# Layer 0's convolution at seven points, the filter's row transform in one-pass products, the last block's tokens in rows of eight

## The chip, the cores and the metric

One Trainium2 chip, all eight cores. Each core runs the same program on one image of the batch of eight, so nothing is exchanged between cores. The metric is the device time in microseconds of the slowest core. Engines are named as in the profile: PE is TensorE (PEld its weight loads), DVE is VectorE, ACT is ScalarE, POOL is GpSimd, SP issues DMAs.

## The reference

Four layers work on x of 8 x 96 x 56 x 56. Cut to what the change touches:

```python
# layer 0: attention over a 7x7 window, whose logits come from a 7x7 convolution of q and k
qk = concat([(q * scale).reshape(B * nh, hd, H, W), k.reshape(B * nh, hd, H, W)], axis=1)   # nh=3, hd=32
attn = conv_general_dilated(qk, w_dm, window_strides=(1, 1), padding=[(3, 3), (3, 3)]) + b_dm
attn = softmax(attn.reshape(B, nh, 49, H, W) + bias_table, axis=2)
out = sum(v_window * attn); x = x + w_proj @ out + b_proj
# layer 1: clustering (not touched)
# layer 2: a filter over the 56*56 tokens, in frequency space, with 192 channels; then a quantised FFN
h = relu(bn(x @ w1)); X = fft(h, axis=1); X' = relu(X * (r + i j) + (rb, ib)); y = ifft(X').real @ w2
y = W2 q(relu(W1 q(x) + b1)) + b2        # inputs rounded to 5 exponent, 2 mantissa bits; sums to 5, 10
# layer 3: attention without softmax over all tokens (one 96x96 matrix), then the same FFN
```

## The kernel before

**Layer 0.** For each of three heads, `queries` makes q and k (four chunks of 7 row pairs, 16 matmul instructions), ScalarE copies them into `qk` (`placed`, line 588; each copy 64 partitions by 392), and the convolution runs along x as a short filter: columns are split by their position modulo 4 and combined, so that 7 taps over 56 columns become 17 products over 14 columns (`FILTERS`, line 262, in 3 groups of 3 members). VectorE makes the inputs of the products (`streams`, line 704): differences of neighbouring columns, each split into a float32r high part (a cast) and a low part (a subtraction). The weights are split in the same way (`short_taps`, line 693), from sums of the raw taps (`FIRST_SUMS` on VectorE, `LATER_SUMS` on GpSimd). TensorE does high x high, low x high and high x low, 4 products in the row direction (`NJ`) for each short tap: 12 matmuls of 392 columns a tap (`convolve`, line 497). The results are combined on VectorE into `logit` (`phases_out`, line 744), where the phases of a column group lie 4 floats apart; ScalarE copies the member that is shared (`base_out`).

After a head's last product, `turn` transposes the logits on TensorE (lines 520 to 532), VectorE subtracts the maximum (`shift`), ScalarE takes exp, VectorE normalises. The probabilities go to DRAM and back as a band matrix (SP), and `gather` (26 matmuls, 52 instructions) multiplies the values. Each head's work from `turn` on comes in two steps. The band tile is one for both steps, so the load for a step waits for the gather of the step before. In the last head the last two groups are convolved in halves (196 columns).

The order of all this is written out by `layer0_order` (line 286); every engine walks the same list and picks its part. It has a stage `late_weights`, in which VectorE prepares the weights of the later layers. A product's result goes to one of eight PSUM banks in turn, and `take`, `full` and `moved` wait for a bank to be free, filled and read.

**Filter block (layer 2).** For each of seven chunks of 8 columns: `up` (16 matmuls), VectorE applies relu and a diagonal to `hid` (line 1653), `dft1` transforms the rows with `f1` (line 1546, three float32 products of 512 columns, two instructions each), ScalarE copies to `rowf` (line 1617), SP stores. Then all is loaded back by columns (`colin`), `dft2` and the inverse follow. TensorE goes up(n+1), dft1(n).

**The last block.** `late_layers` walks seven chunks of 448 tokens through inverse rows (`inv2`, line 1796), `add` (line 1953), norm, FFN (`round1`, `bias1`, three casts to fp8, `ff2`), norm, and then through layer 3 (`attend`, `place` at line 1963, norm, FFN). A chunk of layer 2 is 8 columns of 56 rows, a chunk of layer 3 is 8 rows of 56. The order comes from the tables `LAG_2` and `LAG_3`, which the change leaves alone. Of the three casts one is on each of GpSimd (line 1783), ScalarE (line 1929) and VectorE (line 1994).

## Time and profile before

| | us |
|---|---|
| three runs | 510.49, 537.32, 512.6; median 512.6 |
| the profiled execution | 510.93 |
| span of its slowest core, from first to last instruction | 509.1 |
| spans of the eight cores | 500.4 to 509.1 |

| engine | busy us | share of the span | instructions |
|---|---|---|---|
| TensorE matmul | 457.6 | 90% | 2837 |
| weight loads | 351.3 | 69% | 2837 |
| VectorE | 289.8 | 57% | 600 |
| ScalarE | 158.3 | 31% | 323 |
| GpSimd | 55.8 | 11% | 42 |

Matmuls overlap each other, so TensorE's busy share says little of how near it is to its limit: what counts is how far one instruction starts behind the one before, and where it stands idle. In the rows further below a wait stands in brackets with what ended it. Layer 0 takes the first 219 us or so of the span, layer 1 reaches to about 331, the filter block to about 426, the last block to the end.

### The profile page before, as it was taken

Reading aid. Unit: us, or ns where it says so; the run is one execution under the profiler, and the core shown is the slowest. Engines: PE = TensorE matmul, PEld = TensorE weight load, DVE = VectorE, ACT = ScalarE, POOL = GpSimd, SP = SyncE. Lnnn points to the kernel's source line nnn. Section 1 sums busy time; section 2 is a strip of 40 time slices with the busy share of each in tenths; the row PEclk is TensorE's granted clock in tenths of the full one; section 3 lists DMA queues with packets and bytes.
Section 4 is the critical chain, followed back from the end, with each engine's and each line's share of the span. In section 5 each row is a group of like instructions: output and inputs, shape, how many; then the busy total and the mean of one; then the engine's idle time right before and its main releaser. Section 6 shows DMA issues by size and latency. Waiting matters only on the chain. (4 is left out here: it accounts for less than half of the span.)

```text
span 509.1 us, 7459 instructions; the slowest of 8 cores (500.4 to 509.1 us)
## 1 busy us (share of the span) xinstructions
PE 457.6 (90%) x2837; PEld 351.3 (69%) x2837; DVE 289.8 (57%) x600; ACT 158.3 (31%) x323; POOL 55.8 (11%) x42
## 2 busy tenths in 40 slices
PE   1899998999999978689999899799989998879983
PEld 1598787777797954344878576586669996759551
DVE  3799799963693634065223414644314431997797
ACT  3520302121210212023711112413402230796395
POOL 7200403000000000006220000040000000120011
PEclk9789998999999998899958899789999999999998
DMA  8900000535035554217990071003377742000002
GB/s 219 308 17 0 1 0 1 135 112 118 1 98 149 148 153 116 70 54 200 283 315 2 1 157 34 1 28 160 137 219 160 151 92 68 2 1 3 0 15 82
DMA packets 33291, 48.50 MB, mean 95 GB/s; under 512 B 5512, under 2 KB 29032, under 8 KB 32424
## 3 DMA queue, kind: packets, MB, share of 16 engines
q1 hardware_dynamic: 32232, 46.78, 33.0%
q10 hardware_dynamic: 1024, 1.25, 0.8%
...
## 5 line engine op out<-in xcount | busy, mean ns | idle before, releaser
L514 PE MATMUL psum<-stream_high,wconv_high 128*98 128x392 f32 (+1 forms) x248 | 81.2, 327 | 0.0
L514 PE MATMUL psum<-stream_low,wconv_high 128*98 128x392 f32 (+1 forms) x248 | 80.2, 324 | 0.0
L514 PE MATMUL psum<-stream_high,wconv_low 128*98 128x392 f32 (+1 forms) x248 | 80.1, 323 | 0.0
L162 PE MATMUL psum<-small_consts 128*128 128x320 f32 x186 | 59.6, 467 | 13.1 <-DMA small_consts<-small_in 10.7
L162 PEld LDWEIGHTS psum<-small_consts 128*128 128x128 f32 x186 | 35.6, 201 | 29.3 <-DMA small_consts<-small_in 10.7
L555 PE MATMUL psum<-band,vt 112*32 112x336 f32 (+6 forms) x312 | 40.4, 642 | 7.1 <-DMA band<-image 7.1
L514 PEld LDWEIGHTS psum<-stream_high,wconv_high 128*98 128x98 f32 x248 | 41.6, 168 | 6.1 <-issue 2.2
L514 PEld LDWEIGHTS psum<-stream_high,wconv_low 128*98 128x98 f32 x248 | 41.6, 168 | 4.0
L514 PEld LDWEIGHTS psum<-stream_low,wconv_high 128*98 128x98 f32 x248 | 41.7, 168 | 3.8
L555 PEld LDWEIGHTS psum<-band,vt 112*32 112x32 f32 x312 | 22.3, 131 | 24.4 <-issue 21.3
L761 DVE TENSOR_TENSOR logit<-psum,logit 98x392 f32<-98x392 f32 (+1 forms) x16 | 11.6, 725 | 31.7 <-PE psum L514 31.4
L1653 DVE SCALAR_TENSOR_TENSOR hid<-psum,small_consts 128x384 f32<-128x384 f32 x28 | 15.6, 557 | 21.6 <-PE psum L1533 20.0
L1783 POOL CAST hq<-act 128x448 fp8e5<-128x448 f16 x14 | 10.1, 721 | 156.0 <-DVE act L1987 125.4
L621 ACT ACTIVATE xn<-psum 32x392 f32<-32x392 f32 x24 | 11.7, 489 | 46.6 <-PE psum L555 46.2
L1533 PEld LDWEIGHTS psum<-small_consts,twice 97*128 97x128 f32 x112 | 20.6, 207 | 4.3 <-issue 4.3
L1533 PE MATMUL psum<-small_consts,twice 97*128 97x192 f32 x112 | 21.4, 350 | 1.1 <-PEq L2146 1.1
L1563 PE MATMUL psum<-colin,m 128*128 128x192 f32 x112 | 19.8, 329 | 2.6 <-DMA colin<-turn 2.6
L1617 ACT ACTIVATE rowf<-psum 128x512 f32<-128x512 f32 x21 | 12.5, 597 | 30.4 <-PE psum L1546 30.4
L1563 PEld LDWEIGHTS psum<-colin,m 128*128 128x128 f32 x112 | 18.1, 190 | 3.3 <-issue 3.1
L1666 DVE TENSOR_SCALAR mirrored<-psum,small_consts 128x384 f32<-128x384 f32 (+1 forms) x14 | 8.4, 602 | 19.7 <-PE psum L1563 19.7
L1922 ACT ACTIVATE sum<-psum 128x448 f16<-128x448 f32 x42 | 19.6, 544 | 0.0
L901 POOL MEMSET val<- 1x3136 f32 x1 | 2.7, 2706 | 152.3 <-DVE pooled L1193 152.3
...
## 6 DMA issues: line engine op xcount, KB each, us to landing
...
```

What stands on the lines that cost most here:

```text
L162: nc.tensor.matmul(out[:, 0:WARM_COLS], s.k["ident"][:, :], s.small_consts[:, 0:WARM_COLS], start=True, stop=True)
L514: last = nc.tensor.matmul(ps(key)[0:2 * TAPS, 0:2 * pairs * QV], wconv[w][:, first:first + 2 * TAPS], rows if pairs == QC else rows[:, :, ...
L555: last = nc.tensor.matmul(ps(("av", h, yb, k))[at:at + HD, (lo - y0) * W:(hi + 1 - y0) * W], vt[:, p, HD * h:HD * h + HD], rhs, start=(i = ...
L621: return nc.scalar.activation(out, in_, ACT.Copy)
L761: nc.vector.tensor_tensor(dst, as_logits(ps(key), r), dst, ALU.add).then_inc(emptied(key), 1)
L1533: last = nc.tensor.matmul(ps(key)[:, e * HF:(e + 1) * HF], w, k["w1f"][0:C + 1, :], start=True, stop=True)
L1563: last = nc.tensor.matmul(ps(key)[:, e * HF:(e + 1) * HF], k["m2"][:, f * 128:(f + 1) * 128], colin[n % R][:, 2 * i + e, :], start=True, s ...
L1617: nc.scalar.activation(rowf[n % R][:].rearrange("p n h -> p (n h)")[:, 512 * i:512 * (i + 1)], ps(("dft1", n, i)), ACT.Copy).then_inc(empt ...
L1653: nc.vector.scalar_tensor_tensor(out=hid[n % R][:, 2 * i:2 * i + 2, :], in0=ps(key)[:, 0:2 * HF].rearrange("p (n h) -> p n h", h=HF), scal ...
L1666: folded = nc.vector.tensor_scalar(other, ps(mirror)[:, o:o + count * HF], 0.0, k["sign"][:, :], ALU.max, ALU.mult)
L1783: nc.gpsimd.tensor_copy(hq[n % 2][:, on_pool, :], act1[n % 2][:, on_pool, :], saturate=False).then_inc(hq_pool, 1)
L1922: nc.scalar.activation(sum1[n % 2][:, i, :], ps(("ff1", n, i))[:, 0:CH], ACT.Copy).then_inc(emptied(("ff1", n, i)), 1)
```

## The change

**Layer 0.** The short filter is now evaluated at seven points (1/2, 1, -1, 2, -2, 0 and infinity), with 13 short taps instead of 17: two for each of six points, one for infinity. The pieces:

- ScalarE writes `qk` as four column phases (`[128, NT, 4, SLOT]`), so that VectorE reads packed rows; in this copy neighbours lie 16 floats apart.
- VectorE builds each point's stream from differences and weighted sums (`sums`), and makes the low part; the high part (a cast) of streams and taps is now ScalarE's, with a hand-off there and back for each. GpSimd makes the tap sums of the points 1 and -1, VectorE those of 1/2, 2 and -2.
- Four streams are made ahead of their products (`AHEAD`) instead of two groups. There is one set of stream tiles, one buffer for each point.
- The results: the point 1/2 is written by ScalarE into all four phases of `logit`; of a pair (1 and -1, 2 and -2) ScalarE copies the first, VectorE forms sum and difference and adds them to the four phases; the points 0 and infinity are one VectorE operation each.
- `turn` waits for both pairs and for the points 0 and infinity.
- In the last head three points are whole and four are convolved in halves.

ScalarE's order at the beginning of layer 0, before (L621 and L657 are the copies out of PSUM, named by their tiles):

```order
L229 ACTIVATE small<-small 96x1
L621 ACTIVATE qk<-psum 64x7x56 x8
L621 ACTIVATE vt<-psum 112x384 x3
L657 ACTIVATE base<-psum,small_consts 98x392
L621 ACTIVATE vt<-psum 112x384 x4
L621 ACTIVATE base<-psum 98x392
```

and now:

```order
L647 ACTIVATE wconv_high<-band 128x392
L647 ACTIVATE wconv_high<-second 128x392
L647 ACTIVATE qk<-psum 64x7x14x4 x8
L647 ACTIVATE stream_high<-value 128x435
L647 ACTIVATE vt<-psum 112x384 x3
L647 ACTIVATE wconv_high<-band 128x392 x2
...
L709 ACTIVATE logit<-psum,small_consts 98x392 x4
L647 ACTIVATE vt<-psum 112x384 x4
L647 ACTIVATE wconv_high<-band 128x392 x2
L647 ACTIVATE stream_high<-odd 128x435
```

Two casts of taps now stand ahead of the copies of head 0's qk, and four writes of logits ahead of the cast for the fifth stream.

VectorE's order ahead of the softmax of head 0, before (L759 and L761 are `phases_out`, L716 to L740 the streams of head 1, L773 the first step of the softmax; the late weights stand right above):

```order
L2195 TENSOR_TENSOR small_consts<-small_consts,band 96x96 x2
L759 TENSOR_TENSOR logit<-logit,base 98x392
L761 TENSOR_TENSOR logit<-psum,logit 98x392
L759 TENSOR_TENSOR logit<-logit,base 98x392
L761 TENSOR_TENSOR logit<-psum,logit 98x392
L716 TENSOR_TENSOR part<-qk 128x899
```

and now, from the pair of 2 and -2 on (L753 and L757 are the helpers `combine` and `minus`, the late weights are left out in the middle):

```order
L753 SCALAR_TENSOR_TENSOR pair<-psum,pair 98x392 x2
L753 SCALAR_TENSOR_TENSOR logit<-pair,logit 98x392 x4
L753 SCALAR_TENSOR_TENSOR lag<-qk 128x29x48
L753 SCALAR_TENSOR_TENSOR lag<-qk 128x29x15
L753 SCALAR_TENSOR_TENSOR even<-lag 128x435
L753 SCALAR_TENSOR_TENSOR odd<-lag 128x435
L791 TENSOR_TENSOR value<-odd,even 128x435
L757 TENSOR_TENSOR stream_low<-value,stream_high 128x435
...
L753 SCALAR_TENSOR_TENSOR logit<-psum,logit 98x392
L757 TENSOR_TENSOR odd<-odd,even 128x435
```

Between the late weights and the softmax stand now the two single points, which the transposes wait for, and two streams of head 1; ahead of the late weights a pair and the longest stream.

**The filter's row transform.** `hid` and `f1` are split into high and low float32r parts, and each product of 512 columns becomes three instructions (high x high, high x low, low x high) where one float32 product took two. ScalarE makes the high part, VectorE the low part, two pieces behind (`LOW_LAG`). VectorE's order there is now:

```order
L1767 SCALAR_TENSOR_TENSOR hid<-psum,small_consts 128x384 x2
L1758 TENSOR_TENSOR hid_low<-hid,hid_high 128x384
L1767 SCALAR_TENSOR_TENSOR hid<-psum,small_consts 128x384
L1758 TENSOR_TENSOR hid_low<-hid,hid_high 128x384
L1767 SCALAR_TENSOR_TENSOR hid<-psum,small_consts 128x384
L1758 TENSOR_TENSOR hid_low<-hid,hid_high 128x384
```

Before, `hid` stood there alone, 28 times.

**The last block.** A chunk's tokens lie as 56 rows of 8 instead of 8 columns of 56. So `inv2` writes PSUM with 8 floats between neighbouring columns, while `add` and `place` read `x` and `x_cols` in runs of 8. ScalarE's cast is gone, and GpSimd has two of the three.

The core of the diff:

```diff
+POINTS = 7
...
+FIRST_TAP = [sum(SEGMENTS[:p]) for p in range(POINTS)]
...
+AHEAD = 4
+WHOLE = 3
...
+SCALE = {HALF_POINT: 32 / 45, ONE: -1 / 3, MINUS_ONE: 1 / 9, TWO: 1 / 36, MINUS_TWO: -1 / 60, ZERO: -1 / 2}
...
+    order = [("queries", 0), ("streams", 0), ("values", 0)] + [("streams", n) for n in range(1, AHEAD)]
+    for r, (h, p, q0, n) in enumerate(RUNS):
+        step = (r - FULL_RUNS) // (POINTS - WHOLE) if r >= FULL_RUNS else None
+        if p == AHEAD - 1 and h < last:
+            order += [("queries", h + 1)]
+        order += [("convolve", r)]
+        if r == 0:
+            order += [("values", 1)]
...
+            order += [("gather", h - 2, 1)] if h >= 2 else []
+        if 0 < h < last and p == ZERO:
+            order += [("gather", h - 1, 0)]
+        if step == 0 and p == FIRST_GATHER:
+            order += [("gather", last - 1, 0)]
+        if step == 1 and p == WHOLE:
+            order += [("turn", last, 0), ("normalise", last, 0)]
+        if step == 1 and p == SECOND_GATHER:
+            order += [("gather", last - 1, 1)]
+        if r + AHEAD < NH * POINTS:
+            order += [("streams", r + AHEAD)]
+        if r == AHEAD:
             order += [("late_weights", 0)]
...
+                nc.gpsimd.tensor_tensor(e1, tap[0], tap[2], ALU.add)
+                nc.gpsimd.tensor_tensor(o1, tap[1], tap[3], ALU.add)
+                nc.gpsimd.tensor_tensor(e1b, tap[4], tap[6], ALU.add).then_inc(ones_summed, 1)
+                pool.wait_ge(ones_summed, 1)
+                nc.gpsimd.tensor_tensor(plus_a, e1, o1, ALU.add)
+                nc.gpsimd.tensor_tensor(plus_b, e1b, tap[5], ALU.add).then_inc(ones_summed, 1)
+                pool.wait_ge(ones_summed, 2)
+                nc.gpsimd.tensor_tensor(e1, e1, o1, ALU.subtract)
+                nc.gpsimd.tensor_tensor(e1b, e1b, tap[5], ALU.subtract).then_inc(ones_summed, 1)
+                pool.wait_ge(ones_summed, 3)
...
                 def turn(h, step):
-                    for r in runs_of(h, step):
-                        for m in (1, 2):
-                            moved(pe, ("conv", r, m))
+                    pe.wait_ge(combined, pairs_before(run_of(h, ZERO, step)))
+                    for p in (ZERO, INFINITY):
+                        moved(pe, ("conv", run_of(h, p, step)))
                     for g in (2 * step, 2 * step + 1):
...
             def placed(h, c):
-                src = ps(("qk", h, c))[:, 0:MC * W].rearrange("p (a w) -> p a w", w=W)
+                src = ps(("qk", h, c))[:, 0:MC * W].rearrange("p (a u e) -> p a u e", u=QV, e=4)
                 for first, row in ((0, MC * c + 2), (64, MC * c + 1)):
-                    at = (slice(first, first + 64), slice(row, row + MC), slice(PAD, PAD + W))
-                    yield src[first:first + 64], qk[at]
-            def phase(r, o, i):
-                return logit[:, RUNS[r][2]:RUNS[r][2] + RUNS[r][3], :, 2 * i + o:W:4]
+                    at = (slice(first, first + 64), slice(row, row + MC), slice(0, 4), slice(1, 1 + QV))
...
+                act.wait_ge(taps_summed, 1)
+                for k in range(SEGMENTS[HALF_POINT]):
+                    last = copy(short(0, HALF_POINT, k), at_point[HALF_POINT][k])
+                last.then_inc(taps_rounded, 1)
+                act.wait_ge(cleared, 1)
...
+                def streams(n):
+                    h, p = divmod(n, POINTS)
+                    if h == 0 and p:
+                        short_taps(p)
+                    act.wait_ge(stream_summed, n + 1)
+                    if h:
+                        full(act, ("conv", n - POINTS))
+                    copy(stream[0][:, p, 1:NT - 1, :], summed_at(p)).then_inc(stream_rounded, 1)
...
+                    if p == HALF_POINT:
+                        if h:
+                            for t in range(len(TRG)):
+                                full(act, ("tr", h - 1, t))
+                        full(act, key)
+                        for o in range(4):
+                            last = nc.scalar.activation(phase(r, o), as_logits(ps(key), r), ACT.Identity,
+                                                        bias=s.k["bias0"][:, h:h + 1], scale=SCALE[p] / 2 ** o)
+                        last.then_inc(emptied(key), 1)
+                    elif p in (ONE, TWO):
+                        if pairs_before(r):
+                            act.wait_ge(combined, pairs_before(r))
+                        full(act, key)
+                        at = slice(0, 2 * pairs * QV)
+                        nc.scalar.activation(pair[0][:, at], ps(key)[0:2 * TAPS, at], ACT.Copy,
+                                             scale=SCALE[p]).then_inc(emptied(key), 1)
                 def exponential(h, step):
                     for g in (2 * step, 2 * step + 1):
...
+                def half_sums():
+                    link(combine(half_a, tap[3], 0.5, tap[2]))
+                    link(combine(half_b, tap[6], 0.5, tap[5]))
+                    link(combine(half_a, half_a, 0.5, tap[1]))
+                    link(combine(half_b, half_b, 0.5, tap[4]))
+                    combine(half_a, half_a, 0.5, tap[0]).then_inc(taps_summed, 1)
...
+                def sums(h, p):
+                    if p == HALF_POINT:
+                        minus(even[:, :, :], column(3), column(1))
+                        link(minus(value[:, :, :], column(5), column(3)))
...
+                        flat = qk[:, 1:NT - 1, :, :].rearrange("p r e u -> p r (e u)")
+                        combine(lag[:, :, 0:3, :].rearrange("p r e u -> p r (e u)"), flat[:, :, 0:3 * SLOT], -0.5,
+                                flat[:, :, SLOT:4 * SLOT])
+                        combine(lagged(2), column(2), -0.5, column(3)).then_inc(qk_read, 1)
+                        dve.wait_ge(qk_read, h + 1)
+                        combine(even[:, :, :], lagged(1), -4.0, lagged(3))
+                        link(combine(odd[:, :, :], lagged(2), -4.0, lagged(4)))
...
+                        moved(dve, ("conv", r - 1))
                         full(dve, key)
-                        nc.vector.tensor_tensor(phase(r, 1, i), as_logits(ps(key), r), shared,
-                                                ALU.add).then_inc(emptied(key), 1)
-                    else:
-                        moved(dve, ("conv", GROUPS * h, m))
-                        dst = phase(r, g - 1, i)
-                        link(nc.vector.tensor_tensor(dst, phase(r, 1, i), shared, ALU.add))
+                        at = slice(0, 2 * pairs * QV)
+                        src, total, difference = ps(key)[0:2 * TAPS, at], pair[1][:, at], pair[0][:, at]
+                        link(combine(total, src, SCALE[p], difference))
+                        combine(difference, src, -SCALE[p], difference).then_inc(emptied(key), 1)
+                        moved(dve, key)
+                        total, difference = as_logits(pair[1], r), as_logits(pair[0], r)
+                        for o in range(4):
+                            src = difference if o % 2 else total
...
+                        out = phase(r, 0 if p == ZERO else 3)
+                        combine(out, as_logits(ps(key), r), SCALE.get(p, 1.0), out).then_inc(emptied(key), 1)
...
                 def dft1(n):
...
+                        terms = [(f1[0], high), (f1[0], low), (f1[1], high)]
+                        for t, (weights, tiles) in enumerate(terms):
+                            last = nc.tensor.matmul(ps(key)[0:weights.shape[1], :], weights[:, :],
+                                                    tiles[n % R][:].rearrange("p n h -> p (n h)")[:, 512 * i:512 * (i + 1)],
+                                                    start=(t == 0), stop=(t == 2))
+                        last.then_inc(filled(key), 1)
...
+                def lower(n, i):
+                    dve.wait_ge(high_ready, 4 * n + i + 1)
+                    at = slice(2 * i, 2 * i + 2)
+                    nc.vector.tensor_tensor(low[n % R][:, at, :], hid[n % R][:, at, :], high[n % R][:, at, :],
+                                            ALU.subtract).then_inc(low_ready, 1)
...
+                    for i in on_pool:
+                        pool.wait_ge(act1_ready, NFT * n + i + 1)
+                        nc.gpsimd.tensor_copy(hq[n % 2][:, i, :], act1[n % 2][:, i, :],
+                                              saturate=False).then_inc(hq_pool, 1)
+                pool.wait_ge(hq_pool, len(on_pool) * 2 * NCH)
...
+                    rows = ps(("inv2", n))[0:C, 0:CH].rearrange("c (y x) -> c x y", x=NB2)
...
-                        last = nc.tensor.matmul(ps(("inv2", n))[0:C, 2 * e * W:2 * (e + 1) * W], s.rowin[:, n * NB2 // 2 + e, :],
+                        last = nc.tensor.matmul(rows[:, 2 * e:2 * e + 2, :], s.rowin[:, n * NB2 // 2 + e, :],
...
-                    xcols = s.x[:, :].rearrange("c (y x) -> c x y", x=W)[:, n * NB2:(n + 1) * NB2, :]
+                    x = s.x[:, :].rearrange("c (y n x) -> c n y x", n=NCH, x=NB2)[:, n, :, :]
                     nc.vector.scalar_tensor_tensor(
-                        out=chunk(s.x_cols, n).rearrange("c (x y) -> c x y", y=W),
-                        in0=ps(("inv2", n))[0:C, 0:NB2 * W].rearrange("c (x y) -> c x y", y=W),
-                        scalar=k["shift2"][:, 0:1], in1=xcols, op0=ALU.add, op1=ALU.add).then_inc(
+                        out=chunk(s.x_cols, n).rearrange("c (y x) -> c y x", x=NB2),
+                        in0=ps(("inv2", n))[0:C, 0:CH].rearrange("c (y x) -> c y x", x=NB2),
+                        scalar=k["shift2"][:, 0:1], in1=x, op0=ALU.add, op1=ALU.add).then_inc(
                             emptied(("inv2", n)), 1)
```

## Rows read from the trace of the kernel before

**Rows 1.** Stretches: from:to, length, TensorE, weight loads, VectorE, ScalarE, GpSimd busy us, clock, DMA

```profile
16.00:79.00 63.00, 59.52 (x318) 48.93 (x319) 56.24 (x116) 14.20 (x29) 13.31 (x5) 0.92 0.15 49
426.00:444.00 18.00, 15.33 (x130) 13.39 (x130) 13.51 (x28) 8.56 (x22) 1.69 (x2) 1.00 0.04 9
444.00:458.00 14.00, 10.96 (x79) 7.75 (x77) 13.62 (x40) 14.00 (x36) 3.11 (x4) 1.00 0.00 1
```

**Rows 2.** TensorE in time, convolution, 392 then 196 columns: start, us, line, shapes

```profile
142.96 0.35 PE L514 MATMUL psum<-stream_high,wconv_high 128*98 128x392 f32 x1
...
143.91 0.35 PE L514 MATMUL psum<-stream_high,wconv_low 128*98 128x392 f32 x1
...
157.80 0.26 PE L514 MATMUL psum<-stream_high,wconv_high 128*98 128x196 f32 x1
...
158.38 0.26 PE L514 MATMUL psum<-stream_high,wconv_high 128*98 128x196 f32 x1
```

**Rows 3.** TensorE in time: transposes (L529) and gathers (L555), idle before in brackets

```profile
78.88 1.86 PE L529 MATMUL psum<-small_consts,logit 98*112 98x98 f32 x14 [2.56 <-DVE logit L761]
...
136.63 1.39 PE L529 MATMUL psum<-small_consts,logit 98*112 98x98 f32 x14
...
176.78 6.78 PE L555 MATMUL psum<-band,vt 112*32 112x56 f32 x52
...
192.30 6.74 PE L555 MATMUL psum<-band,vt 112*32 112x280 f32 x52 [3.40 <-DMA band<-image]
```

**Rows 4.** VectorE in time, layer 0: start, us, line, shapes

```profile
16.81 2.97 DVE L793 TENSOR_TENSOR band<-band 128x392 f32<-128x392 f32 x5
...
67.06 0.25 DVE L2162 TENSOR_SCALAR small_consts<-small_consts 128x192 f32<-128x192 f32 x1
...
75.18 0.86 DVE L759 TENSOR_TENSOR logit<-logit,base 98x392 f32<-98x392 f32 x1
...
78.52 1.09 DVE L716 TENSOR_TENSOR part<-qk 128x899 f32<-128x899 f32 x1
...
83.59 0.61 DVE L740 TENSOR_TENSOR stream_low<-quarter,stream_high 128x435 fp32r<-128x435 f32 x1
84.12 0.56 DVE L773 TENSOR_REDUCE stat<-psum 112x8 f32<-112x392 f32 x1
...
93.94 1.55 DVE L754 TENSOR_TENSOR logit<-psum,base 98x392 f32<-98x392 f32 x2
```

**Rows 5.** Groups by line and shape: busy us, mean ns, idle before: fp8 casts

```profile
L1783 POOL CAST hq<-act 128x448 fp8e5<-128x448 f16 x14 | 10.1, 721 | 156.0 <-DVE act L1987 125.4 <-PE psum L1852 24.4 <-PE psum L1863 6.2
...
L1929 ACT ACTIVATE hq<-act 128x448 fp8e5<-128x448 f16 x14 | 8.2, 588 | 0.0
```

**Rows 6.** Instructions on tile qk: ns min/median/max, first and last start

```profile
L621 ACT ACTIVATE qk<-psum x24: 496/498/502, 17.9 to 104.4; 64x392 f32<-64x392 f32 x24
L737 DVE TENSOR_TENSOR quarter<-qk x6: 935/943/1729, 24.4 to 112.1; 128x435 f32<-128x435 f32 x6
```

**Rows 7.** The same for two copies on ScalarE: L615 writes 64 bytes apart, L1151 packed

```profile
L615 ACT ACTIVATE xn<-x x2: 2861/2873/2885, 9.2 to 11.9; 96x1568 f32<-96x1568 f32 x2
...
L1151 ACT ACTIVATE xn<-twice x1: 2810/2810/2810, 249.9 to 249.9; 96x3136 f32<-96x3136 f32 x1
```

**Rows 8.** Stretch behind TensorE's stop, columns as in rows 1, clock seventh

```profile
79.60:83.00 3.40, 3.40 (x16) 3.11 (x15) 3.23 (x7) 0.00 (x0) 1.80 (x1) 0.50 0.02 5
```

**Rows 9.** TensorE in time, filter block: up product and row transform

```profile
338.64 2.74 PE L1546 MATMUL psum<-hid,small_consts 128*128 128x512 f32 x6
341.22 2.77 PE L1533 MATMUL psum<-small_consts,twice 97*128 97x192 f32 x16
```

**Rows 10.** Lines of the last block: the two adds, and one inverse-row chunk

```profile
L1953 DVE SCALAR_TENSOR_TENSOR x_cols<-psum,small_consts,x x7: 1029/1040/1049, 429.6 to 443.4; 96x448 f32<-96x448 f32 x7
...
L1963 DVE TENSOR_TENSOR x<-x_cols,psum x7: 972/977/1005, 474.7 to 488.3; 96x448 f32<-96x448 f32 x7
...
442.00 1.01 PE L1796 MATMUL psum<-small_consts,x_cols 128*96 128x112 f32 x8 [0.56 <-DVE xt_first L1976]
```

389 lines of the change are left out of this document (196 added, 193 removed).

## The prediction, made before the changed kernel ran

> **What bounds the kernel now.** I read three views in this order. First the table of stretches [rows 1]: from 16 to 79 us, which is the first head of layer 0, TensorE is busy 59.5 and VectorE 56.2 of 63 us, so both are nearly full. From 426 to 444 us, where the last block starts, VectorE has 13.5 and TensorE 15.3 us of work, and from 444 to 458 us ScalarE has no idle time (14.0 of 14) and VectorE 13.6. The chain of waits reaches back only to 426.9 us, so layer 0 has to be read in the order of time. There TensorE's rows [rows 2] follow each other without a gap. A convolution matmul of 392 columns starts every 0.19 us, one of 196 columns every 0.097 us. The only long stop of the first two heads stands in [rows 3]: the first head's transposes wait 2.56 us for a VectorE instruction. The two last heads end in a chain through DMA: gather (1, 1) starts at 176.78 and takes 6.78, and gather (2, 0) starts at 192.30, 8.74 us after it ends, held by the band load. The third view is VectorE's timeline [rows 4]: an operation on 435 packed floats takes 0.61 us, and the next starts 0.53 after its start.
>
> **The convolution on TensorE.** Before, a head has 17 short taps, now 13 (six points of two, one of one), each 4 times 3 matmuls. Counted over the heads and half steps, 480 full and 264 half matmuls become 384 and 168: 96 x 0.19 + 96 x 0.097 = 27.5 us less TensorE time, if TensorE stays the one waited for. It does not.
>
> **VectorE's queue.** It gains tap sums and loses the casts to ScalarE. Prices: an unlinked operation of 435 is 0.53, one that the next waits for 0.65. 899 elements took 1.09 [rows 4], so (1.09 - 0.61) / 464 = 1.03 ns per element, and the new one of 1392 costs 1.6. On logits, whose neighbours lie 16 bytes apart, 392 elements took 0.86 (0.80 to the next). Each stream now also crosses to ScalarE and back (0.6 for the cast, priced by 448 elements in 0.588 [rows 5], and about 0.1 for the two hand-offs). In heads 1 and 2 the seven streams are then 3.0, 5.2, 1.85, 3.0, 1.85, 2.5, 2.5 = 19.9 us. A pair of points costs 4.5 (two on PSUM, 1.2; four on logits, 3.3), twice per head; the two single points 0.86 each. The softmax stays at 9.8 (84.12 to 93.94). That makes 40.4 us a head, against 29.6 (convolution) + 3.0 (queries, 16 instructions of 392 columns) + 13.5 (two gathers) + 1.9 (transposes) = 48.0 on TensorE. By the busy time alone VectorE has room; the order takes it away.
>
> **ScalarE's new places.** Packed, 392 elements from PSUM take 0.50 [rows 6]. But ScalarE now writes qk into four column phases: neighbours lie 64 bytes apart. No row shows this copy. The nearest is the copy of x at the start [rows 7], which also writes 64 bytes apart: 1568 elements in 2.87 us, 1.83 ns each, where the packed 3136 took 2.81, 0.90 each. So the upper bound is 0.50 + 392 x 0.93 ns = 0.86 per copy, the lower 0.50. VectorE shows the same for reads: 435 from qk at 16 bytes took 0.94 [rows 6], 0.61 packed. I take 0.86, the price of the nearest access pattern, for the eight qk copies (6.9 a head instead of 4.1) and for the four phase writes of the half point (3.4). The Trainium skill (Advanced Engine Details and Errata, Memory Cachelines) says that SBUF has lines of 16 bytes and that an access pattern that changes line at every element pays; the two copies agree. By the packed price the sum would end 12 us lower (first rival).
>
> **The walk through head 0.** The five tap sums end at 19.8, as before [rows 4]. ScalarE first copies two taps (1.1), then places qk: 20.9 + 6.9 = 27.8. VectorE's streams 0 to 3, with the low parts of their taps and the sums of the points at two, are 3.3 + 8.05 + 3.0 + 3.3: 45.45. ScalarE then has the half point's four writes (3.4), four value copies (2.0), two taps (1.1) and the cast ahead of VectorE's next step: stream 4 ends at 52.7, not 47.5. Stream 5 (2.7), the pair (4.5) and stream 6 (2.4) reach 62.3. ScalarE places head 1's qk only after its cast of stream 6: 68.6. Stream 7 (3.0), pair (4.5), stream 8 (5.2), the late weights (8.1, from 67.06 to 75.18 [rows 4]), point (0.9), stream 9 (1.85), point (0.9): 93.1. TensorE has done all convolutions before the transposes by about 76, so it waits some 17 us where it waited 2.56: its 27.5 us are first spent here. Transposes start at 93.1 instead of 78.88.
>
> **Head 1.** VectorE goes on: stream 3.0, softmax 9.8, streams 1.85 + 2.5, pair 4.5, stream 2.5, wait for head 2's qk 6.2, stream 3.0, pair 4.5, 5.2 + 0.9 + 1.85 + 0.9: 93.1 + 46.7 = 139.8. TensorE needs 1.9 + 6 x 4.55 + 2.3 + 3.0 + 6.7 = 41.2, so 134.3, and waits. So the second transposes start 139.8 against 136.63: +3.2.
>
> **The tail of layer 0.** After them TensorE has 1.4 (transposes) + 6.7 (gather) + 9.1 (two full points) + 7.0 (72 half matmuls) + 6.8 (gather (1, 0)): 170.8. A pause has a price: behind the stop of 2.56 the granted clock fell to half for 3.4 us [rows 8], from 2.4 to 1.2 GHz, worth 1.4 us of convolution. With it 172.2. The band load (8.7) then starts gather (1, 1) at 180.9 against 176.78, +4.1, and what follows keeps its spacing (the half-step work beside it, 6 us, fits under each load). Layer 0: **+4.1**.
>
> **The row transform** [rows 9]: three products of 2 instructions took 2.58 us (338.64 to 341.22); nine one-pass ones of 512 columns, by the slope of [rows 2] (0.093 for 196 columns), 0.245 each, 2.2. Seven chunks: 2.7 less. VectorE gains 4 subtractions a chunk, about 0.5 each: 4.0 busy of TensorE's 4.8 a chunk, hidden. The last chunk has no successor to hide two of them: +0.5. **-2.2**, which passes to the column load behind it.
>
> **The last block.** The x add took 1.039 and the attention add 0.981 [rows 10] since they read 224 bytes apart; in runs of 8 I price them as packed, 0.62: 7 x 0.42 and 7 x 0.36 less on VectorE. ScalarE loses 14 casts of 0.588. GpSimd has two of 0.72 a chunk instead of one [rows 5], 1.45 in a chunk of about 3 us, beside VectorE's own cast: hidden. Between the first add at 429.6 and 444 TensorE had only about 2 us of idle time (15.3 busy in 18 from 426 on [rows 1], part of the rest before the first add), so at most 2 of the 2.9 come out; from 444 on VectorE's 13.6 of 14 leave 0.4; the attention adds bring about 1.1 of 2.5, as TensorE is nearly as full. **-3.5**, bounds 0 and -5.5.
>
> **Sum**: 4.1 - 2.2 - 3.5 = -1.6 on this execution of 510.9 (span 509.1): 509.3. The median of the three runs shown is 512.6, 1.7 above it, the lowest 510.5; between the two I put the time at 510.0.
>
> **Rivals.**
> - **ScalarE's strided writes cost as packed.** For it: its reads of strided PSUM in the last block show no price. Against: [rows 7]. Head 0 loses 2.8 + 1.4 + 2.8 of waiting and head 1 another 2.8; TensorE then becomes the limit near 130.5. Layer 0 ends 6.6 earlier than before instead of 4.1 later: 510.9 - 12.3 = 498.6, faster.
> - **The PSUM writes of the inverse rows** (slower than before). Its eight instructions a chunk now write columns 32 bytes apart. No row has such a write: the lower bound is nothing, the upper one a doubling, as strided SBUF accesses doubled. That is 0.12 more on each of 56 instructions [rows 10], 6.6 us on TensorE in a stretch with 2 idle, so it ends 4.6 later instead of 2.0 earlier: 515.9. From 0.15 us an instruction the change no longer gains; 2% slower would take 0.37. The same page of the skill says that patterns in PSUM that are not contiguous slow matmuls significantly; by that rule this case comes true.
> - **VectorE's operations are longer than priced**, through GpSimd's seven additions (now while the first tap sums run) or DMA: an operation on qk took 1.73 instead of 0.94 beside GpSimd [rows 6]. Ten per cent on some 105 us of VectorE work up to 139.8 is +10: 519.
> - **The convolution gains in full**, VectorE hiding everything: 510.9 - 27.5 - 5.7 = 478. The walk speaks against it at three places.
>
> **How the numbers follow.** Forecast 0.45, packed ScalarE writes 0.24 (498.6), PSUM writes 0.13 (mostly 516), longer VectorE 0.15 (519 and more), full gain 0.03. The range reaches from 498 to 519. This kernel's measurement tells 2%, about 10 us, from no change. Faster by that takes 502.4 or less: 0.24. Slower takes 523 or more, the far ends of two cases: 0.09. The rest, 0.67, is within.
>
> **What would show it.** The qk copies at 0.86 (0.50 is the first rival); TensorE idle about 17 us ahead of the first transposes, at about 93, and some 5 ahead of the second, at about 140; the convolution matmuls still 0.19 apart; the row transform's chunk at 4.8 instead of 5.2; the inverse rows' instructions still 0.12 apart; the adds at 0.62. I am wrong if the first transposes start before 88 or after 100, or if the end of layer 0 is not within 5 us of 219.6.

## The result and the profile after

The changed kernel takes **524.3 us** (median of four runs, 523.9 to 525.6), against 511.6 for the kernel before (median of four runs; three of them 510.5 to 512.6). The fourth, 537.3, is a slow execution, as some kernels here show now and then whatever the change, and the ratios leave these out. The ratio is **1.027, with a 95% interval from 1.023 to 1.030**: slower. The prediction was 510.0 within 498 to 519, so both the time and the side were missed. The profiled execution has a span of 522.3 us on its slowest core (core 1); the eight cores need 515.7 to 522.3.

To see where the time went, the table takes from both traces the first or last instruction of a stage on each core, and the mean over the eight cores. "Second transposes" are those of head 1. The metric itself is that of the slowest core, whose total also holds what the untouched layer 1 happened to take on it.

| mean over eight cores, us | before | after | difference | forecast |
|---|---|---|---|---|
| first transposes start | 78.4 | 94.2 | +15.8 | about +14 |
| second transposes start | 135.4 | 141.9 | +6.5 | +3.2 |
| layer 0, last gather ends | 214.2 | 226.3 | +12.1 | +4.1 |
| from there to the filter's first up product (layer 1, untouched) | 113.3 | 114.3 | +1.0 | 0 |
| row transform, first up product to last row product | 36.8 | 37.2 | +0.5 | -2.2 |
| from there to the first add of the last block | 60.8 | 61.5 | +0.7 | 0 |
| last block, first add to VectorE's last instruction | 76.4 | 75.8 | -0.6 | -3.5 |

So the loss is layer 0, and two gains that were forecast aren't there. The differences add up to 13.7 us where the forecast had -1.6. Of these 15.3 us, 8.0 lie in layer 0, 2.7 in the row transform, 2.9 in the last block and 1.7 in the stretches that the change doesn't touch.

The table of stretches (from:to, length, busy us of TensorE, weight loads, VectorE, ScalarE and GpSimd, clock, DMA), for the stretches that answer to [rows 1], and the one behind TensorE's first stop, that answers to [rows 8]:

```profile
16.00:79.00 63.00, 55.46 (x269) 41.95 (x268) 43.26 (x69) 29.87 (x50) 11.70 (x6) 1.00 0.13 44
...
94.50:98.00 3.50, 3.50 (x19) 3.32 (x18) 2.80 (x5) 1.69 (x3) 2.26 (x1) 0.50 0.00 0
...
440.00:458.00 18.00, 16.39 (x138) 14.26 (x138) 13.08 (x33) 9.35 (x24) 3.00 (x4) 1.00 0.00 1
458.00:472.00 14.00, 10.43 (x76) 7.61 (x75) 13.63 (x38) 11.95 (x29) 5.80 (x9) 1.00 0.01 2
```

TensorE's work ahead of the first transposes is done by 79.3, and VectorE was busy only 43 of 63 us, where it was busy 56 before. Neither engine is full, which is what a loss by order looks like.

TensorE in time (start, us, line; in brackets the idle time before and what ended it), answering to [rows 3]:

```profile
94.17 2.51 PE L542 MATMUL psum<-small_consts,logit 98*112 98x98 f32 x14 [14.90 <-DVE logit L753]
...
141.96 1.36 PE L542 MATMUL psum<-small_consts,logit 98*112 98x98 f32 x14 [1.86 <-DVE logit L753]
147.36 6.45 PE L568 MATMUL psum<-band,vt 112*32 112x56 f32 x52 [4.04 <-ACT logit L709]
...
187.27 6.41 PE L568 MATMUL psum<-band,vt 112*32 112x56 f32 x52 [1.66 <-DMA band<-image]
```

The first line is the wait that was forecast. The third is one that was not: gather (0, 1) stands 4.04 us for ScalarE. ScalarE's own rows there:

```profile
144.01 3.10 ACT L709 ACTIVATE logit<-psum,small_consts 98x392 f32<-98x392 f32 x4
147.14 1.53 ACT L724 ACTIVATE prob<-prob 112x686 f32<-112x686 f32 x1
```

These are the four writes of head 2's half point into `logit`. They can't begin before head 1's transposes have read that tile (until 143.3; a cast of 0.57 us stands between), and until they end at 147.1 the point's PSUM bank isn't free. The band for this gather isn't what it waits for: its load had landed at 141.1.

VectorE in time, the places where head 0 is lost, answering to [rows 4]:

```profile
69.92 0.61 DVE L757 TENSOR_TENSOR even<-qk 128x435 f32<-128x435 f32 x1 [6.49 <-ACT qk L647]
...
82.44 0.25 DVE L2276 TENSOR_SCALAR small_consts<-small_consts 128x192 f32<-128x192 f32 x1
...
93.07 0.85 DVE L753 SCALAR_TENSOR_TENSOR logit<-psum,logit 98x392 f32<-98x392 f32 x1
```

VectorE stands 6.49 us for the copies of head 1's q and k (forecast: from 62.3 to 68.6), then come the late weights, then the last single point, which the transposes wait for. Its end at 93.9 was forecast for 93.1.

One thing at the start stands in a rival and not in the sum. VectorE's first tap sums, and GpSimd's beside them:

```profile
18.35 1.27 DVE L753 SCALAR_TENSOR_TENSOR second<-band 128x392 f32<-128x392 f32 x1
...
22.24 0.57 DVE L753 SCALAR_TENSOR_TENSOR band<-band 128x392 f32<-128x392 f32 x1
```

```profile
20.45 1.34 POOL L425 TENSOR_TENSOR band<-band 128x392 f32<-128x392 f32 x1
```

While GpSimd adds (until 21.8), three sums take 1.26 or 1.27 us each; the last, behind it, takes 0.57. They end at 22.8 instead of the 19.8 that was forecast, and ScalarE places head 0's qk by 30.4 instead of 27.8.

The convolution's spacing, answering to [rows 2]:

```profile
162.64 0.38 PE L527 MATMUL psum<-stream_high,wconv_high 128*98 128x392 f32 x1
...
163.26 0.37 PE L527 MATMUL psum<-stream_high,wconv_high 128*98 128x392 f32 x1
...
167.09 0.28 PE L527 MATMUL psum<-stream_high,wconv_high 128*98 128x196 f32 x1
...
169.34 0.27 PE L527 MATMUL psum<-stream_high,wconv_high 128*98 128x196 f32 x1
```

Three matmuls lie between the first two rows: 0.62 / 3 = 0.21 us, where it was 0.19. Between the last two lie 21: 0.107 instead of 0.097. The granted clock is 1.00 in both kernels there.

The row transform, TensorE and then VectorE, answering to [rows 9]:

```profile
350.01 0.50 PE L1636 MATMUL psum<-hid_high,f_high 128*128 128x512 f32 x1 [1.42 <-DVE hid_low L1758]
...
352.19 2.77 PE L1624 MATMUL psum<-small_consts,twice 97*128 97x192 f32 x16
355.05 0.50 PE L1636 MATMUL psum<-hid_high,f_high 128*128 128x512 f32 x1
```

```profile
353.04 0.56 DVE L1767 SCALAR_TENSOR_TENSOR hid<-psum,small_consts 128x384 f32<-128x384 f32 x1 [1.22 <-PE psum L1624]
353.52 0.55 DVE L1758 TENSOR_TENSOR hid_low<-hid,hid_high 128x384 fp32r<-128x384 f32 x1
...
354.45 0.55 DVE L1758 TENSOR_TENSOR hid_low<-hid,hid_high 128x384 fp32r<-128x384 f32 x1
```

The nine products take 2.18 us (350.01 to 352.19), as priced. But from the up product to the next row product it is 2.86 us instead of 2.60, since the fourth low part ends at 355.00, and the first row product stands 1.42 us. A chunk takes 5.04 us instead of 5.18.

The last block, lines by group (busy us, mean ns), of GpSimd and VectorE, and the inverse rows, answering to [rows 5, 10]:

```profile
L1903 POOL CAST hq<-act 128x448 fp8e5<-128x448 f16 x28 | 19.6, 728 | 147.9 <-DVE act L2101 116.2 <-PE psum L1973 24.0 <-PE psum L1983 7.7
```

```profile
L2115 DVE TENSOR_SCALAR out<-sum,small_consts 96x448 f16<-96x448 f16 x14 | 6.4, 454 | 0.0
L2108 DVE CAST hq<-act 128x448 fp8e5<-128x448 f16 x14 | 6.1, 437 | 0.1
L2066 DVE SCALAR_TENSOR_TENSOR x_cols<-psum,small_consts,x 96x448 f32<-96x448 f32 x7 | 4.7, 673 | 14.9 <-PE psum L1917 14.8
...
L2077 DVE TENSOR_TENSOR x<-x_cols,psum 96x448 f32<-96x448 f32 x7 | 4.3, 612 | 1.6 <-PE psum L1925 1.3
```

```profile
442.23 1.70 PE L1917 MATMUL psum<-small_consts,x_cols 128*96 128x112 f32 x16
```

The two adds fell about as forecast, to 0.67 and 0.61. Sixteen matmuls of the inverse rows take 1.70 us (0.106 each), as in the kernel before:

```profile
428.62 1.70 PE L1796 MATMUL psum<-small_consts,x_cols 128*96 128x112 f32 x16
```

But `out` (L2115), which the change doesn't touch, rose, and VectorE's own cast to fp8 (L2108) rose from 0.384 to 0.437 us. In the kernel before `out` was:

```profile
L2001 DVE TENSOR_SCALAR out<-sum,small_consts 96x448 f16<-96x448 f16 x14 | 5.0, 357 | 0.1
```

### The profile page after: what moved, and what is told of

The parts are those of the page before. It is cut to its first block and busy times, and to the rows that moved or that the text cites. A ratio compares the mean times of both kernels' runs of the same rounds, so it can differ in the third digit from the quotient of the medians.

```text
span 521.4 us, 7161 instructions; the slowest of 8 cores (515.7 to 522.3 us)
## 1 busy us (share of the span) xinstructions
PE 438.2 (84%) x2666; PEld 331.6 (64%) x2666; DVE 300.2 (58%) x622; ACT 196.0 (38%) x379; POOL 69.3 (13%) x58
## 5 line engine op out<-in xcount | busy, mean ns | idle before, releaser
L527 PE MATMUL psum<-stream_high,wconv_high 128*98 128x392 f32 (+1 forms) x184 | 65.6, 356 | 8.7 <-DVE stream_low L757 8.7
L163 PE MATMUL psum<-small_consts 128*128 128x320 f32 x186 | 60.2, 470 | 12.8 <-DMA small_consts<-small_in 10.3
L527 PE MATMUL psum<-stream_high,wconv_low 128*98 128x392 f32 (+1 forms) x184 | 64.6, 351 | 0.0
L527 PE MATMUL psum<-stream_low,wconv_high 128*98 128x392 f32 (+1 forms) x184 | 64.6, 351 | 0.0
L527 PEld LDWEIGHTS psum<-stream_high,wconv_high 128*98 128x98 f32 x184 | 31.9, 174 | 16.1 <-DVE stream_low L757 9.4
L1903 POOL CAST hq<-act 128x448 fp8e5<-128x448 f16 x28 | 19.3, 715 | 148.7 <-DVE act L2101 116.5
L527 PEld LDWEIGHTS psum<-stream_low,wconv_high 128*98 128x98 f32 x184 | 32.0, 174 | 5.2
L527 PEld LDWEIGHTS psum<-stream_high,wconv_low 128*98 128x98 f32 x184 | 31.8, 173 | 5.4
L753 DVE SCALAR_TENSOR_TENSOR logit<-pair,logit 98x392 f32<-98x392 f32 (+1 forms) x28 | 21.4, 839 | 0.2
L1711 ACT ACTIVATE hid_high<-hid 128x384 fp32r<-128x384 f32 x28 | 14.5, 523 | 15.8 <-DVE hid L1767 9.6
L647 ACT ACTIVATE qk<-psum 64x392 f32<-64x392 f32 x24 | 20.1, 839 | 0.4
## 6 DMA issues: line engine op xcount, KB each, us to landing
band<-taps_in SPq DMA_DIRECT2D x1, 1372.0 KB, 12.8
```

The lines of the kernel that those rows point to most:

```text
L163: nc.tensor.matmul(out[:, 0:WARM_COLS], s.k["ident"][:, :], s.small_consts[:, 0:WARM_COLS], start=True, stop=True)
L527: last = nc.tensor.matmul(ps(key)[0:2 * TAPS, 0:2 * pairs * QV], wconv[w][:, first:first + 2 * TAPS], rows if pairs == QC else rows[:, q0: ...
L647: return nc.scalar.activation(out, in_, ACT.Copy)
L753: return nc.vector.scalar_tensor_tensor(out=out, in0=scaled, scalar=factor, in1=other, op0=ALU.mult, op1=ALU.add)
L1711: nc.scalar.activation(high[n % R][:, 2 * i:2 * i + 2, :], hid[n % R][:, 2 * i:2 * i + 2, :], ACT.Copy).then_inc(high_ready, 1)
L1903: nc.gpsimd.tensor_copy(hq[n % 2][:, i, :], act1[n % 2][:, i, :], saturate=False).then_inc(hq_pool, 1)
```

## The experiments

Each is the changed kernel with one thing different, except where it says so, and was timed against the kernel before on the same chip. "Ratio" is to that kernel.

| | median us | ratio [95%] | first, second transposes | layer 0 ends | rows | last block |
|---|---|---|---|---|---|---|
| before | | | 78.4, 135.4 | 214.2 | 36.8 | 76.4 |
| changed kernel | 524.3 | 1.027 [1.023, 1.030] | 94.2, 141.9 | 226.3 | 37.2 | 75.8 |
| queries earlier | 515.4 | 1.008 [1.005, 1.011] | 88.4, 134.2 | 218.2 | 37.2 | 75.8 |
| gather later | 520.5 | 1.016 [1.010, 1.023] | 94.0, 141.7 | 222.1 | 37.9 | 75.9 |
| read order of before | 520.4 | 1.018 [1.011, 1.026] | 94.1, 141.6 | 224.4 | 37.2 | 75.9 |
| jump in the write | 523.2 | 1.023 [1.017, 1.029] | 93.8, 141.3 | 223.8 | 37.2 | 75.8 |
| qk packed | 516.2 | 1.010 [1.007, 1.013] | 88.3, 134.0 | 217.5 | 37.6 | 75.9 |
| low parts in the chunk | 522.3 | 1.020 [1.013, 1.026] | 94.2, 141.8 | 226.1 | 35.2 | 75.9 |
| casts as before | 521.7 | 1.020 [1.014, 1.025] | 93.8, 141.5 | 225.6 | 37.2 | 74.7 |
| layer 0 as before | 510.1 | 0.999 [0.996, 1.003] | 77.8, 135.1 | 213.7 | 37.2 | 76.0 |
| all mended | 505.2 | 0.990 [0.983, 0.996] | 88.7, 131.3 | 210.1 | 35.1 | 74.7 |
| + low parts deferred | 504.0 | 0.986 [0.980, 0.992] | 86.9, 129.6 | 208.6 | 35.3 | 74.7 |
| + gathers earlier | 504.7 | 0.988 [0.981, 0.996] | 86.7, 129.6 | 207.8 | 35.1 | 74.6 |

The five columns of stages are means over the eight cores, taken as in the first table ("rows" is the row transform). They repeat to a few tenths, so they decide where a total doesn't: the stretch of layer 1, in which no kernel here differs, took 112.5 to 116.8 us in these traces, and that goes into every total. There a core's time goes with its granted clock. In the run with the queries earlier it is 110.8 us on a core with a mean of 0.938 and 119.3 on one with 0.871. What makes the clock differ there was not followed.

**Layer 0 as before** (its whole code, with the new row transform and the new last block).

```diff
-                def convolve(r):
-                    h, p, q0, pairs = RUNS[r]
...
+                def convolve(r, m):
+                    h, g, q0, pairs = RUNS[r]
...
```

> The changed kernel with layer 0 as it was before, so that only the row transform and the last block are changed. Theory: of the 13 us that the change costs, layer 0 makes 12 (226.3 against 214.2 us at its end, mean over the cores), and the two other parts, priced at -5.7, make almost nothing: -0.5 in the last block and between +0.5 and -0.5 in the row transform. Then the time is 510 to 512, within 0.3% of before. Rival: the two parts gain what was forecast, and layer 0 costs more than its own stretch shows, because later stages start in another clock state: 505.

Measured 510.1, ratio 0.999. Layer 0 makes the whole loss, and the two other parts together are worth nothing that can be measured. The forecast's -5.7 for them is refuted (its ratio would be 0.989). That leaves two questions: why layer 0 lost 12 instead of 4, and what ate the 5.7.

**Queries earlier.**

```diff
-        if p == AHEAD - 1 and h < last:
+        if p == AHEAD - 2 and h < last:
             order += [("queries", h + 1)]
```

> The changed kernel with the queries of the next head one point earlier in the list, so that ScalarE places them while it is idle and before its cast of the sixth stream. Theory: VectorE's two idle times of 6.5 and 6.4 us ahead of the first stream of heads 1 and 2 are on the path to the transposes. Then the first transposes start at about 88.5 instead of 94.2, the second at about 131.5 instead of 142 (where TensorE becomes the limit), and layer 0 ends 9 to 10 us earlier: 514.5. Rival: the order of PSUM banks or the band loads take it back, then layer 0 ends less than 4 us earlier, and the time is above 520.

ScalarE now places q and k while VectorE is still at the pair, and VectorE's first stream of head 1 (64.34) follows without a wait, where 6.49 us stood before it:

```profile
63.60 0.60 DVE L757 TENSOR_TENSOR stream_low<-lag,stream_high 128x435 fp32r<-128x435 f32 x1
64.34 0.61 DVE L757 TENSOR_TENSOR even<-qk 128x435 f32<-128x435 f32 x1
```

```profile
88.61 1.20 PE L542 MATMUL psum<-small_consts,logit 98*112 98x98 f32 x6 [9.27 <-DVE logit L753]
...
135.02 1.35 PE L542 MATMUL psum<-small_consts,logit 98*112 98x98 f32 x14
139.91 1.73 PE L568 MATMUL psum<-band,vt 112*32 112x56 f32 x15 [3.54 <-ACT logit L709]
```

Layer 0 ends 8.1 us earlier (9 to 10 expected), the time is 515.4 (514.5 expected). The second transposes now stand without a wait, so head 1 has TensorE as its limit, at 134 instead of the 131.5 that was expected. The bank wait stays at 3.54: it is a matter of its own.

**Gather later.**

```diff
-            order += [("gather", h - 2, 1)] if h >= 2 else []
+        if h >= 2 and p == ONE:
+            order += [("gather", h - 2, 1)]
         if 0 < h < last and p == ZERO:
```

> The changed kernel with gather (0, 1) one convolution later in the list. Theory: TensorE's 4.04 us of idle time ahead of that gather is a wait for a PSUM bank, the one with the third head's half point, which ScalarE can read only after the transposes, since it writes the same tile of logits. With a convolution in between, the wait is filled, and what follows starts 4 us earlier: 520.3. Rival: what is late there is the band load, and the wait only moves behind the convolution: 524.

```profile
141.34 1.36 PE L543 MATMUL psum<-small_consts,logit 98*112 98x98 f32 x14 [1.76 <-DVE logit L754]
...
148.88 6.47 PE L569 MATMUL psum<-band,vt 112*32 112x56 f32 x52
```

The gather has no wait left, and layer 0 ends 4.2 us earlier (222.1 instead of 226.3): 520.5, with 520.3 expected. The rival, a late band load, is refuted. The banks go round in the order of the products. Behind head 2's half point come the transposes (4 banks) and the gather (4 banks), so the eighth of them needs the half point's own bank, and `gather` takes all its four banks ahead of its first matmul.

**The order in which a matmul reads.** The first run changes the read alone, the second also makes the jump in the write. (A third form, in which VectorE and ScalarE read the results from PSUM in the order that goes with the new read, gave no time.)

```diff
-rows = stream[q][...].rearrange("p (a q) v -> p q a v", a=2)
+rows = stream[q][...].rearrange("p (a q) v -> p a q v", a=2)
...
-last = nc.tensor.matmul(ps(key)[0:2 * TAPS, 0:2 * pairs * QV],
+last = nc.tensor.matmul(ps(key)[0:2 * TAPS, 0:2 * pairs * QV].rearrange("t (q a v) -> t a q v", a=2, v=QV),
```

> The changed kernel, but a convolution matmul reads its stream in the order of the kernel before (all rows of one half, then the other). The results are read from PSUM as the changed kernel reads them, so the halves of a logit map are exchanged and the attention is computed from the wrong logits; the amount of work is the same. Theory: the new order of reading (a jump of fourteen rows after every 14 columns) is what makes a matmul of 392 columns start every 0.21 us instead of 0.19. Then the spacing goes back to 0.19 (196 columns: 0.107 to 0.097), and layer 0 ends 1.5 to 2 us earlier, total about 522.5. Rival: the longer spacing has another cause, then it stays at 0.21.

> The changed kernel; a convolution matmul reads its stream in the order of the kernel before, and the jump after every 14 columns is made in the write to PSUM instead, so that everything else reads what it read. Theory: only the read's order costs, since the inverse rows' matmuls of the last block write PSUM 32 bytes apart at the spacing that they had before; then 0.19 us, as in the run beside it. Rival: the jump costs on either side, then 0.21 or more.

Read alone:

```profile
155.85 0.35 PE L527 MATMUL psum<-stream_high,wconv_high 128*98 128x392 f32 x1
...
158.69 0.35 PE L527 MATMUL psum<-stream_high,wconv_high 128*98 128x392 f32 x1
```

and with the jump in the write:

```profile
155.88 0.36 PE L527 MATMUL psum<-stream_high,wconv_high 128*98 128x392 f32 x1
...
158.72 0.36 PE L527 MATMUL psum<-stream_high,wconv_high 128*98 128x392 f32 x1
```

Both are 15 matmuls in 2.84 us, 0.189 each. So it is the reading of the stream that costs 0.021 us a matmul, and a PSUM write that jumps after every 14 columns costs nothing. Layer 0 ends 1.9 and 2.5 us earlier, where 1.5 to 2 were expected. The whole times (520.4 and 523.2) differ as layer 1's stretch does in the two traces (112.5 us at a granted clock of 0.922, and 115.2 at 0.899), not as layer 0.

**qk packed.** This is the first rival's premise, made true by force.

```diff
-at = (slice(first, first + 64), slice(row, row + MC), slice(0, 4), slice(1, 1 + QV))
-yield src[first:first + 64], qk[at].rearrange("p a e u -> p a u e")
+at = (slice(first, first + 64), slice(row, row + MC), slice(0, 4), slice(0, 16))
+flat = qk[at].rearrange("p a e u -> p a (e u)")[:, :, 4:4 + W]
+yield src[first:first + 64], flat.rearrange("p a (u e) -> p a u e", e=4)
```

> The changed kernel, but ScalarE writes qk packed in rows of 56, not into four column phases, so the convolution works on the wrong columns; all amounts of work are the same. This tries the first rival's price by itself. Theory: the copy falls from 0.84 to about 0.50, which is 2.8 us in each of the eight-copy groups: the first transposes start 5.5 us earlier (88.7), the second at 134 (TensorE's limit), and layer 0 ends 6 to 8 us earlier: 517. Rival: the copy's time is not in its write pattern (its two ends are PSUM and a partition offset), then it stays at 0.84 and the time at 524.

The instructions on the tile `qk` in the changed kernel, and in this one (ns, least, median, largest):

```profile
L647 ACT ACTIVATE qk<-psum x24: 802/846/870, 23.7 to 123.8; 64x392 f32<-64x392 f32 x24
```

```profile
L648 ACT ACTIVATE qk<-psum x24: 473/492/493, 24.4 to 116.3; 64x392 f32<-64x392 f32 x24
```

0.85 against 0.49: the price of writing 64 bytes apart is 0.35 us on 392 elements, and it alone is worth 8.8 us at the end of layer 0 (6 to 8 expected here). The forecast's price for this copy (0.86, by [rows 7]) was right.

**Low parts in the chunk.**

```diff
-                    if at >= LOW_LAG:
-                        lower(*pieces[at - LOW_LAG])
-                for piece in pieces[-LOW_LAG:]:
-                    lower(*piece)
+                    if i:
+                        lower(n, i - 1)
+                    if i == 3:
+                        lower(n, i)
```

> The changed kernel; in the filter's row transform VectorE makes the low part of a piece right behind the next piece of hid and the last one at the end of its chunk, instead of two pieces behind. Theory: TensorE's first product waits 1.4 us and each later one 0.1 (0.26 against an up product that starts early) for low parts which VectorE queues behind pieces of the next chunk. Then the time from the first up product to the last row product goes from 37.23 to about 35 us (mean over the cores). Rival: ScalarE's high parts are late themselves (8 in a row ahead of its copies), and VectorE now waits for them inside a chunk: 37 or more.

```profile
352.74 0.50 PE L1636 MATMUL psum<-hid_high,f_high 128*128 128x512 f32 x1 [0.98 <-DVE hid_low L1758]
...
354.95 2.77 PE L1624 MATMUL psum<-small_consts,twice 97*128 97x192 f32 x16
357.42 0.53 PE L1636 MATMUL psum<-hid_high,f_high 128*128 128x512 f32 x1
```

Up to the next row product it is now 2.47 us, and a chunk takes 4.68 (352.74 to 357.42) instead of 5.04. The first wait fell only from 1.42 to 0.98. Together 35.2 instead of 37.2, as expected. This is 1.6 below the kernel before. A wait of about 1 us stays at its start. The larger part of it has its cause in VectorE's rows:

```profile
346.31 1.42 DVE L1752 CAST f_high<-small_consts 128x128 fp32r<-128x128 f32 x1 [3.16 <-PEq L2260]
```

VectorE splits `f1` (this cast, and 0.29 us for the low part) ahead of the first piece of `hid`, which so starts 1.66 us behind the first up product, where it was 0.93 on seven of the eight cores before: 0.73 later. In the changed kernel it is the same. No run moves this split.

**Casts as before** (ScalarE has its own again, the new layout stays).

```diff
-        on_pool, on_dve = (0, 1), 2
+        on_pool, on_act, on_dve = 0, 1, 2
...
+                def cast(n):
+                    nc.scalar.activation(hq[n % 2][:, on_act, :], act1[n % 2][:, on_act, :], ACT.Copy,
+                                         saturate=False).then_inc(hq_act, 1)
```

> The changed kernel with the casts of the last block as before (one each on GpSimd, ScalarE and VectorE). Theory: with two casts a chunk GpSimd is at work when VectorE's 16-bit operation on the FFN's output runs, which takes 0.63 instead of 0.33 us then; a chunk takes 3.25 us instead of 2.97 where VectorE is full. Undone, that operation takes about 0.36 on average instead of 0.45, and the stretch from the first add to the end goes from 75.8 to about 73.5 us: 522. Rival: ScalarE is full again, as it was before the change, and the stretch stays at 75.8 or above: 524.

```profile
L2116 DVE CAST hq<-act 128x448 fp8e5<-128x448 f16 x14 | 5.5, 390 | 0.1
L2123 DVE TENSOR_SCALAR out<-sum,small_consts 96x448 f16<-96x448 f16 x14 | 4.8, 342 | 0.2
```

```profile
457.00:470.00 13.00, 10.25 (x75) 7.48 (x76) 12.61 (x37) 12.61 (x33) 3.07 (x4) 1.00 0.00 0
```

`out` went back from 0.454 to 0.342. The stretch went from 75.8 to 74.7, half of what was expected. From the first `out` to the fifth it is 12.8 us here, as in the kernel before, and 13.5 in the changed kernel (means over the cores). So GpSimd's second cast does lengthen VectorE's work. The second row fits the rival's side, though no run parts it from the rest: now ScalarE and VectorE are both busy 12.61 of 13 us.

**All mended.** Queries earlier, gather later, the read order of before with the jump in the write, low parts in the chunk, casts as before, all in one kernel.

> The changed kernel with all that the single runs showed: the queries of the next head one point earlier (-8.1 us at layer 0's end, mean over the cores), gather (0, 1) one convolution later (-4.1), streams read in the order of before with the jump in the write to PSUM (-2.2), low parts within their chunk in the row transform (-2), and the casts of the last block as before (-1.1). Theory: the gains are at different places and add: 524.3 - 17.5 = 507, below before. Rival: they overlap, since TensorE limits the second head once VectorE is earlier, and the band loads hold the chain at the end: 511, not below before.

505.2, ratio 0.990 [0.983, 0.996]: below the kernel before, by less than 2%. Layer 0 ends 4.1 us before it, the row transform gains 1.6, the last block 1.7. The sum of the single gains was 17.5, the drop is 19. At layer 0's end the three single gains make 14.8, and the drop is 16.2. So they don't overlap.

**Low parts deferred**, on top of it.

```diff
-                    dve.wait_ge(stream_rounded, n + 1)
+                    pending.append(n)
+
+                def lows():
...
+                    n = pending.pop()
+                    h, p = divmod(n, POINTS)
+                    dve.wait_ge(stream_rounded, n + 1)
...
                         phases_out(h)
+                        lows()
```

> The run before in this list, and VectorE makes the low part of a stream behind the results of the next convolution instead of right behind its sum. Theory: each stream costs VectorE 0.63 us of idle time, the way to ScalarE's cast and back; where results of a pair or of a single point stand next, that time is filled. First transposes 1 to 2 us earlier, second ones not (TensorE limits), layer 0's end 0 to 2 us earlier: 506. Rival: the low part is now what a later convolution waits for: 508 or more.

**Gathers earlier**, on top of that.

```diff
-FIRST_GATHER, SECOND_GATHER = ZERO, MINUS_TWO
+FIRST_GATHER, SECOND_GATHER = MINUS_TWO, TWO
```

> The run before in this list with gather (1, 0) after the second instead of the third half point of the third head, and gather (1, 1) after the first instead of the second. Theory: the end of layer 0 is a chain gather, band load of 8.8 us, gather, which starts with gather (1, 0); it starts 2.35 us earlier (24 half matmuls), and so does all behind it: 504. Rival: its band isn't loaded by then, or the softmax comes late, and TensorE waits as long as it gained: 506.

The first gives 1.5 us at layer 0's end, and the second transposes came earlier too, which wasn't expected. The second gives 0.8 instead of 2.35. In time, the first and the third of the last four gathers, with the low parts deferred, and then with the gathers earlier:

```profile
155.01 6.74 PE L569 MATMUL psum<-band,vt 112*32 112x280 f32 x52
...
186.64 6.82 PE L569 MATMUL psum<-band,vt 112*32 112x280 f32 x52 [3.82 <-DMA band<-image]
```

```profile
151.73 6.73 PE L569 MATMUL psum<-band,vt 112*32 112x280 f32 x52
...
185.17 6.68 PE L569 MATMUL psum<-band,vt 112*32 112x280 f32 x52 [3.65 <-DMA band<-image]
```

Gather (1, 0) starts 3.3 us earlier, gather (2, 0) only 1.5. Its band load waits for the gather before it and for the store of its own probabilities. The first ended at 177.6 and now ends at 173.9. The second landed at 177.3 and now lands at 176.7, since the last head's first transposes start only 0.9 us earlier (164.3 instead of 165.3), and so it is now the one waited for. As whole times these three (505.2, 504.0, 504.7) can't be told apart. All three intervals lie below 1, at 1.0 to 1.4% less than the kernel before, which is under the 2% that the forecast set as the least to be told from no change.

## Why the prediction was wrong

**The mechanism of the first two heads was right, its closeness in part luck.** VectorE's order, ScalarE's strided copies (0.85 measured, 0.86 priced) and the late weights put the first transposes at 94.2 (93.1 forecast), after TensorE had stood 14.9 us (about 17). But "the five tap sums end at 19.8, as before" missed by 3.0 us, since GpSimd's additions lie beside them. It showed as 0.8 at the transposes because the way from the end of stream 3 to the end of stream 4, where VectorE waits for ScalarE, took 6.1 us instead of 7.25 (the four writes of the half point 3.1 instead of 3.4), and the rest went in small steps. The second transposes started at 142.0 (139.8), so 2.2 late, with TensorE standing 1.86 us ahead of them instead of some 5: its longer matmuls fill that wait. The band load then spaced the gathers as forecast: gather (1, 1) starts 8.8 us after the end of gather (1, 0).

**"After them TensorE has 1.4 (transposes) + 6.7 (gather) + ...: 170.8" is the step that failed most.** It sums TensorE's work between the second transposes and the end of gather (1, 0) as if nothing stood in it. Measured, gather (1, 0) ends at 178.46 instead of 172.2. The terms: 2.2 from the late start, 4.04 from the bank, 1.7 from the longer matmuls (48 at 0.021 and 72 at 0.010), and 1.4 back that were charged for the clock: 172.2 + 6.5 = 178.7. The walk followed engines and semaphores but not the ring of eight banks, where ScalarE's late reading of the half point holds a gather that has nothing to do with it. The run with the gather later shows this alone (4.2 us at layer 0's end).

**"Each 4 times 3 matmuls ... 96 x 0.19"** took the spacing from a kernel that reads its stream in another order. The new spacing, 0.210, is worth 1.9 us (run with the read order) where TensorE is on the path. Where VectorE limits it costs nothing.

**The row transform: -2.2 forecast, +0.5 measured.** The products cost what was said (2.18). The step that failed is "VectorE gains 4 subtractions a chunk ...: hidden". By busy time they are, but the last two of a chunk are queued behind pieces of hid that wait for TensorE, so a chunk gained 0.14 us instead of 0.4. The first chunk's wait (1.3 us on the mean, from the up product to the row product 6.9 instead of 5.6) was put at nothing, where only the last chunk had been thought of; the split of `f1` ahead of the first hid is a part of it.

**The last block: -3.5 forecast, -0.6 measured.** The adds' price was right (0.67 and 0.61 for 0.62). The step that failed is "GpSimd has two of 0.72 a chunk instead of one, ... hidden". They were hidden as work of their own, and lengthened `out` on VectorE from 0.33 to 0.63 in six of 14 chunks, four of them in the stretch where VectorE is full (13.63 of 14 us above). That is 1.1 of the 2.9 us that are missing, by the run with the casts. The other 1.8 are sizes. With the casts as before the x adds bring 1.0 us up to the first `out` instead of 2.0 (16.0 us behind the first add, 17.0 before, means over the cores). The stretch behind it brings nothing instead of 0.4, and the attention adds bring 0.7 instead of 1.1. Why these are smaller was not tried; that ScalarE's own load caps them is a guess from its 12.61 busy of 13 us.

**The rivals.** ScalarE's writes at the packed price: refuted in the changed kernel, and its worth measured by force (8.8 us against 10.7 in the forecast). Slow PSUM writes of the inverse rows: refuted, 1.70 us for 16 as before, and the jump in the convolution's write costs nothing either. There the Trainium skill (Advanced Engine Details and Errata, Memory Cachelines) says that non-contiguous patterns in PSUM slow matmuls significantly; both measurements go against it, and they decide. Longer VectorE operations was nearest in size (519 forecast), and its cause is real in two places: at the first tap sums, as it said, where it cost 3.0 us of which at most 0.8 reached the transposes, and in the last block, where it wasn't named. So it isn't what made layer 0 late. No rival held the bank wait, so the range ended at 519.

Order weighs as much as price here. Moving the queries by one point gives 8.1 us, nearly as much as packing the copies of qk (8.8), and moving the gather by one gives 4.2. Queries and packing both shorten the same wait of 6.49 us, and no run has both, so they can't be added. Both moves can be read from the order of the instructions alone.

What stays open: what a later split of `f1` would give at the start of the row transform, why the layout of the last block brings half of its price, and what makes the granted clock differ in layer 1's stretch between cores and runs whose code is the same there.
